# Cross-attention and a masked feed-forward on one core: the opening, the steps that turn x, and the end in another order

**Profiler page.** How to read it: one execution, slowest core, us unless ns; L and a number is a source line. 1 busy time by engine, 2 the same in 40 slices (tenths; PEclk the granted TensorE clock), 3 DMA queues, 4 the chain that set the end, 5 groups by cost and what they waited for, 6 DMA issues and landing times.

```text
span 1120.2 us, 15375 instructions
## 1 busy us (share of the span) xinstructions
PE 1075.8 (96%) x5568; PEld 898.9 (80%) x5568; DVE 798.8 (71%) x1366; ACT 546.0 (49%) x1060; POOL 245.3 (22%) x198
## 2 busy tenths in 40 slices
PE   5899999999999999978999999999999999997898
PEld 4778888888888888867788888888888888886787
DVE  6876666677676666697878676666667676668884
ACT  4564646454453646445554544645454544544410
POOL 3360404031130404032143120404030120403000
PEclk9999999999999999998999999999999999999999
DMA  6530302011020203002532020302011030201024
GB/s 206 179 94 1 94 0 82 12 42 52 0 94 0 94 0 137 13 11 85 170 113 95 1 94 0 94 0 94 0 47 47 0 94 0 84 0 39 1 75 150
DMA packets 49894, 66.93 MB, mean 60 GB/s; under 512 B 4176, under 2 KB 22096, under 8 KB 49872
## 3 DMA queue, kind: packets, MB, share of 16 engines
q1 hardware_dynamic: 49872, 66.64, 18.2%
HBM read 60.34 MB, written 6.29 MB: 59 GB/s over the span
## 4 chain that ended last, share of the span: by engine, by line
PE 86%; DVE 10%; ACT 2%; issue 1%; DMA 1%; POOL 0%; SPq 0%; ACTq 0%; DVEq 0%
PE ps L843 74%; PE ps L886 5%; PE ps L897 4%; PE ps L855 1%; PE ps L877 1%; DVE scoresT L675 1%; DVE probs L678 1%; DVE stats L611 1%; DVE probs L704 1%; DVE x_stage L640 1%; DMA wkv_stage<-wkv 1%; DVE row_max L680 1%; DVE acc L730 1%; DVE o_lo L594 0%; DVE q_lo L595 0%
## 5 line engine op out<-in xcount | busy, mean ns | idle before, releaser
L303 POOL TENSOR_TENSOR wo_lo<-wo_stage,wo_hi 128x512 fp32r<-128x512 f32 x64 | 81.3, 1303 | 682.3 <-ACT wo_hi L382 682.3
L843 PE MATMUL ps<-xT_hi,wq_hi 128*128 128x512 f32 x512 | 203.1, 397 | 1.8 <-DVE k_both L595 1.8
L843 PE MATMUL ps<-wo_hi,o_hi 128*128 128x512 f32 x512 | 199.9, 390 | 1.3 <-DVE o_lo L594 1.3
L843 PE MATMUL ps<-wo_lo,o_hi 128*128 128x512 f32 x512 | 199.8, 390 | 0.0
L843 PE MATMUL ps<-xT_lo,wq_hi 128*128 128x512 f32 x512 | 199.6, 390 | 0.0
L843 PE MATMUL ps<-wo_hi,o_lo 128*128 128x512 f32 x512 | 199.3, 389 | 0.0
L843 PE MATMUL ps<-xT_hi,wq_lo 128*128 128x512 f32 x512 | 199.2, 389 | 0.0
L595 DVE SCALAR_TENSOR_TENSOR q_lo<-ps,bias_now,q_hi 128x512 fp32r<-128x512 f32 x128 | 95.5, 750 | 133.6 <-ACT q_hi L382 133.5
L675 DVE TENSOR_TENSOR scoresT<-ps,scoresT 64x512 f32<-64x512 f32 x128 | 87.9, 687 | 93.4 <-ACT scoresT L382 91.4
L382 ACT ACTIVATE q_hi<-ps,bias_now 128x512 fp32r<-128x512 f32 x128 | 88.0, 689 | 117.9 <-PE ps L843 117.9
L843 PEld LDWEIGHTS ps<-xT_hi,wq_hi 128*128 128x128 f32 x512 | 96.2, 188 | 24.9 <-DVE k_both L595 2.0
(11 more groups left out here) (90 smaller groups left out, 1882.5 us busy)
## 6 DMA issues: line engine op xcount, KB each, us to landing
wo_stage<-wo SPq DMA_DIRECT2D x16, 1024.0 KB, 5.4
wq_stage<-wq SPq DMA_DIRECT2D x15, 1024.0 KB, 5.7
wkv_stage<-wkv SPq DMA_DIRECT2D x32, 256.0 KB, 5.0
acc<-x SPq DMA_DIRECT2D x4, 1024.0 KB, 5.7
x_stage<-x SPq DMA_DIRECT2D x3, 1024.0 KB, 7.0
wo_stage<-ctxT SPq DMA_DIRECT2D x8, 256.0 KB, 6.8
ctx_stage<-ctxT SPq DMA_DIRECT2D x8, 256.0 KB, 3.7
out<-acc SPq DMA_DIRECT2D x2, 1024.0 KB, 5.2
```

Source lines behind the costliest of these rows:

```text
L303: return nc.gpsimd.tensor_tensor(lo, stage, f32(hi), ALU.subtract)
L843: mm = nc.tensor.matmul(o, a, b, start=(3 * n + i == 0), stop=(3 * n + i == last))
```

**Starting point.**

| what | before |
|---|---|
| median of 3 runs | 1122.41 us |
| profiled execution, own time | 1122.0 us |
| span of its trace | 1120.2 us |
| TensorE matmul busy | 1075.8 us (96%) |
| VectorE, ScalarE, GpSimd busy | 798.8, 546.0, 245.3 us |
| chain that ended last | PE 86%, DVE 10%, ACT 2% |
| granted clock 62 to 500 us; 500 to 515 us | 1.00; 0.66 |
| 16 turns of x at 1050.12 us | 1.91 us |

**Reference program.**

```python
def _layernorm(x, axis=-1, eps=1e-05):
    m = jnp.mean(x, axis=axis, keepdims=True)
    v = jnp.var(x, axis=axis, keepdims=True)
    return (x - m) / jnp.sqrt(v + eps)

q = (query @ Wq + bq).reshape(B, L, NKV, G, HDIM)          # query = _layernorm(x)
k_, v_ = jnp.split(kv @ Wkv + bkv, 2, axis=-1)
scores = jnp.einsum('blkgd,bmkd->bkglm', q, k) * scale
attn = jax.nn.softmax(scores, axis=-1)
o = jnp.einsum('bkglm,bmkd->blkgd', attn, v).reshape(B, L, NHEAD * HDIM)
x = x + (o @ Wo + bo)
x = x + jnp.einsum('bsh,oh->bso', _layernorm(x), W * mask)
```

**Change tried.** x group 4, the first feed-forward block's, is turned inside step 30 as groups 2 and 3 are in steps 14 and 15, and that block's product runs at the head of step 31, ahead of its attention. The feed-forward order becomes groups 0, 2, 1, 3, their banks become [1, 2, 0, 3], and the third block is normalized into the weight's staging tile. In the steps that turn x, VectorE normalizes ahead of the first low part of q. GpSimd's list waits for `xn_done` (x normalized) or `turned_back` at several places. The mean and variance come from one instruction per tile in place of seven small ones per group. In the opening VectorE makes the first low part of wk, the root comes ahead of the wk copy, the first K product starts when two tiles of ctx are split, and x group 1 is turned ahead of the V product.

```diff
-    FFN_ORDER = [0, 2, 3, 1]
-    STAGED = [0, 1, 2, 3, 4, 7]
+    FFN_ORDER = [0, 2, 1, 3]
+    STAGED = [0, 1, 2, 3, 4, 6]
...
+        def normed_x(r):
+            return wq_stage if r == 6 else x_stage
...
-        LAST_TURNED = 2 * HALVES - 1
+        LAST_TURNED = 2 * HALVES
... GpSimd
-            wk_part(0)
-            pool.wait_ge(xn_done, NT)
+            pool.wait_ge(ctx_ready, 2)
             ctx_parts(0, (2, 3))
...
+            pool.wait_ge(turned_back, 2)
             acc_parts(0)
...
+            with pool.Fori(1, NKV - 1) as g:
+                wo_parts(g)
+                group(g + 1)
+            pool.wait_ge(xn_done, 3 * NT)
+            wo_parts(NKV - 1)
+            ctx_parts(2, (0,))
...
+            pool.wait_ge(xn_done, 5 * NT)
+            wo_parts(2 * NKV - 1)
             q01_part(2 * NKV)
             q23_part(2 * NKV)
... ScalarE, opening
+            roots(0)
             wk_hi_part(0)
-            roots(0)
... VectorE
-                nc.vector.tensor_tensor(mean[:, :], stats[:, :, 1], stats[:, :, 4], ALU.add)
-                nc.vector.tensor_tensor(gap[:, :], stats[:, :, 1], stats[:, :, 4], ALU.subtract)
-                nc.vector.tensor_tensor(var[:, :], stats[:, :, 2], stats[:, :, 5], ALU.add).then_inc(aggr_done, 1)
...
+                for j in range(NT):
+                    last = nc.vector.bn_aggr(moments[:, j, :], stats[:, j, :])
+                last.then_inc(aggr_done, 1)
+                dve.wait_ge(aggr_done, r + 1)
+                nc.vector.tensor_scalar(var[:, :], moments[:, :, 1], EPS, None, ALU.add).then_inc(var_done, 1)
...
+                if turning and n == 1:
+                    pT_lo_part(S, 0)
+                    pT_lo_part(S, 1)
+                if turning:
                     norm_stats(refill)
-                if more:
-                    k_lo_part(S + 1)
-                    q_lo_part(S + 1, 0)
-                if refill is not None:
+                k_lo_part(S + 1)
+                if turning:
                     normed(refill)
...
+                q_lo_part(S + 1, 0)
+                q_lo_part(S + 1, 1)
+                q_lo_part(S + 1, 2)
+                if turning:
+                    xT_lo_parts(refill)
...
+            def last_step(S):
+                norm_stats(5)
+                pT_lo_part(S, 0)
+                pT_lo_part(S, 1)
+                normed(5)
+                ffn_sums(4, (0, 1))
+                o_lo_parts(S)
+                ffn_sums(4, (2, 3))
+                xT_lo_parts(5, (0, 1))
+                norm_stats(6)
+                y_sum(S, HALVES - 1, 1, 0)
+                normed(6)
...
             norm_stats(0)
             normed(0)
+            dve.wait_ge(wk_hi_done, 1)
+            nc.vector.tensor_tensor(wkv_lo[:, 0, :, :], wkv_stage[:, 0, :, :], f32(wkv_hi[:, 0, :, :]),
+                                    ALU.subtract).then_inc(wk_ready, 1)
... TensorE
+            def proj_first_k():
+                for k in range(KT):
+                    pe.wait_ge(ctx_ready, max(2, k + 1))
+                    for i, (w, c) in enumerate(((wkv_hi, cT_hi), (wkv_hi, cT_lo), (wkv_lo, cT_hi))):
+                        mm = nc.tensor.matmul(bank(B_K), w[:, 0, k, :], c[:, k, 0:GT], start=(k == 0 and i == 0),
+                                              stop=(k == KT - 1 and i == 2))
+                mm.then_inc(k_mm, 1)
...
+            def last_step(S):
...
+                ffn(4)
+                for r in range(2):
+                    pe.wait_ge(pT_ready, S * 2 + (r + 1))
+                    pe.wait_ge(y_left, S * NT + (2 * r + 2))
+                    attend(r)
+                turn_x(5, tiles=(0, 1))
+                project_out(S, False)
+                turn_x(5, tiles=(2, 3))
+                ffn(5, (0, 1))
+                turn_x(6, (S + 1) * NT)
+                ffn(5, (2, 3))
+                ffn(6, (0, 1))
+                pe.wait_ge(xT_ready, 7 * NT)
+                turn_x(7)
+                ffn(6, (2, 3))
+                ffn(7)
...
             pe.wait_ge(k_ready, 2)
             proj_q(0, 3)
+            turn_x(1)
             pe.wait_ge(wv_ready, 1)
...
-            turn_x(1, first_scores=True)
```

More of the change, by code:

```diff
@@ L109, in xattn_ffn @@
         stats = sb("stats", [P, NT, 6])
-        mean, gap, var, root, guess, square, rstd = [
-            sb(n, [P, NT]) for n in ("mean", "gap", "var", "root", "guess", "square", "rstd")]
+        moments = sb("moments", [P, NT, 2])
+        var, root, guess, square, rstd = [
+            sb(n, [P, NT]) for n in ("var", "root", "guess", "square", "rstd")]
         ps = [ctx.enter_context(nc.psum_tensor(f"ps{b}", [P, 512], F32)) for b in range(8)]
@@ L228, in load_x @@
             def load_x(r):
-                sp.wait_ge(xT_mm, r * NT)
+                if r < 6:
+                    sp.wait_ge(xT_mm, r * NT)
+                else:
+                    sp.wait_ge(q23_ready, 2 * NKV + 1)
                 source = x_groups[r] if r < 4 else out_groups[FFN_ORDER[r - 4]]
-                sp.dma_start(x_stage[:, :, :], source).then_inc(x_loaded, 16)
+                sp.dma_start(normed_x(r)[:, :, :], source).then_inc(x_loaded, 16)
             def load_ctx(r, tiles=range(KT)):
@@ L247, in _ @@
             load_first()
-            load_ctx(1, (0, 1))
             load_x(1)
-            load_ctx(1, (2, 3))
+            load_ctx(1)
             sp.wait_ge(ctx_ready, 2 * KT)
@@ L282, in _ @@
             sp.dma_start(wo_stage[:, :, :], out_groups[FFN_ORDER[0]]).then_inc(rest_loaded, 16)
-            load_x(7)
+            load_x(6)
             for r in range(4, 8):
@@ L331, in wo_parts, with group @@
                 last.then_inc(wo_ready, 1)
+            def group(G):
+                wk_part(G)
+                q01_part(G)
+                q23_part(G)
+                wv_part(G)
             def ctx_parts(r, tiles=range(KT)):
@@ L354, in _ @@
             pool.wait_ge(bo_loaded, 16)
+            pool.wait_ge(turned_back, 2)
             acc_parts(0)
[L356 to L375, removed]
+            wo_parts(0)
+            group(1)
+            pool.wait_ge(turned_back, 4)
+            acc_parts(1)
+            with pool.Fori(1, NKV - 1) as g:
[4 more added lines that the diff above has]
+            ctx_parts(2, (0,))
+            wk_part(NKV)
+            ctx_parts(2, (1,))
+            q01_part(NKV)
+            q23_part(NKV)
+            ctx_parts(2, (2,))
+            wv_part(NKV)
+            ctx_parts(2, (3,))
+            pool.wait_ge(xn_done, 4 * NT)
+            ctx_parts(3)
+            wo_parts(NKV)
+            acc_parts(2)
+            group(NKV + 1)
+            pool.wait_ge(turned_back, 2 * STEPS + 4)
+            acc_parts(3)
+            with pool.Fori(NKV + 1, 2 * NKV - 1) as g:
+                wo_parts(g)
+                group(g + 1)
+            pool.wait_ge(xn_done, 5 * NT)
+            wo_parts(2 * NKV - 1)
             q01_part(2 * NKV)
@@ L426, in roots, with xT_hi_parts @@
                 nc.scalar.activation(root[:, :], var[:, :], ACT.Sqrt).then_inc(root_done, 1)
-            def xT_hi_parts(r):
-                for j in range(NT):
+            def xT_hi_parts(r, tiles=range(NT)):
+                for j in tiles:
                     act.wait_ge(xT_mm, r * NT + (j + 1))
@@ L489, in o_hi_parts, with step @@
                          bank(B_O[i]).rearrange("p (x l) -> p x l", l=L)).then_inc(o_hi_done, 1)
-            def step(S, G, n, more=True, refill=None):
-                turning = refill is not None and refill <= LAST_TURNED
+            def step(S, G, n, refill=None):
+                turning = refill is not None
+                new_ctx = turning and refill < 2 * HALVES
                 next_qkv = n == 0
-                next_kv = n == 0 and not (refill is not None and not turning)
-                if more:
-                    k_hi_part(S + 1, G + 1, 1 - n)
+                next_kv = n == 0 and not (turning and not new_ctx)
+                if new_ctx and n == 1:
+                    pT_hi_part(S, 0)
+                    pT_hi_part(S, 1)
+                k_hi_part(S + 1, G + 1, 1 - n)
+                if n == 0:
+                    wo_hi_part(G)
+                if turning:
+                    roots(refill)
+                if new_ctx:
+                    ctx_hi_parts(refill, (0,))
+                q_hi_part(S + 1, 0)
+                if next_kv:
+                    wk_hi_part(G + 1)
+                if new_ctx:
+                    ctx_hi_parts(refill, (1,))
+                q_hi_part(S + 1, 1)
+                if next_qkv:
+                    q01_hi_part(G + 1)
+                q_hi_part(S + 1, 2)
+                if turning:
+                    xT_hi_parts(refill)
+                    q_hi_part(S + 1, 3)
+                    o_hi_parts(S)
@@ new lines, in step @@
+                    q_hi_part(S + 1, 3)
+                if next_qkv:
+                    q23_hi_part(G + 1)
+                if new_ctx:
+                    ctx_hi_parts(refill, (2,))
```

(265 more changed lines are left out.)

50 lines of the change are left out of this document (4 added, 46 removed).

**Outcome.** Run time went down by 2.2%.

The changed kernel takes 1097.83 us (median of four runs, 1096.68 to 1098.06) against 1123.13 us before (median of four): the ratio is 0.978 with a 95% interval of 0.9765 to 0.9795. The profiled execution took 1097.7 us, its span is 1095.9 us.

What follows compares the result with a forecast made beforehand. TensorE was taken to bound the kernel, its matmuls filling 96% of the span. Gains of 10 + 4 + 4 + 3 + 4 = 25 us gave 1097 us, 1090 to 1106 eight times in ten.

Steps and rivals of the forecast that it cites:

- Step 14: Wait for normalized x falls from 9.38 us to under 1, and faster turns return about 2 more; 10 us won.
- eight slow operations: Step 14: eight small VectorE operations slowed beside GpSimd, at 1 us each, make up most of the 9.38 us wait.
- Step 15: TensorE's 2.4 us wait for normalized x in step 15; about 4 us won there.
- Step 30 and the end: Step 30: slow normalizing and the 4.19 us scores wait, 4 us with the clock; end: last softmax covered, 3 us.
- The wait for x behind the mask: Step 30: the mask still stands ahead, so a wait of 2 us stays.
- the waits that it named at the end: At the last softmax: 1.97, 1.27 and 0.37 us go, covered by the first feed-forward product; 3 us in all.
- The opening: Start: quicker small operation, root about 1.2 us earlier, first K product on two tiles, later softmax free of GpSimd; 4 us.
- the wait for the first scores: Opening: turning x ahead of the scores gives part of the gain back, since nothing then fills this wait.
- The way to the other side: Loop: held, reordered GpSimd delivers low parts late, 2 us wait in each of 16 groups, 1129 us; given little chance.

**Why the prediction was right, and which term missed.**

The main cause: in the steps that turn x, GpSimd ran its subtractions while VectorE normalized x, and seven of VectorE's small operations in step 14 then took 1.1 to 1.25 us each instead of about 0.17. TensorE waited for the result, 9.38 us in step 14, and turned x at a lower clock afterwards. The change holds GpSimd back by three waits until x is normalized, and that removes it: from the start of the statistics to the start of the last step of normalizing VectorE took 13.9 us in step 14 before (491.99 to 505.85) and 6.4 us with the three holds alone (494.10 to 500.50). The holds alone in the old kernel took it from 1122.01 to 1108.42 us; the new kernel without its holds took 1110.62 in place of 1097.83. So some 13 of the 25 us are the holds', shown from both sides.

Rows of the old kernel on which this and the points below rest: VectorE and GpSimd in step 14, then TensorE at the first probabilities, in steps 15 and 30 and at the end.

```profile
491.99 2.47 DVE L611 BATCH_NORM_STATS2 stats<-x_stage 128x6 f32<-128x512 f32 x4
...
494.89 1.25 DVE L616 TENSOR_TENSOR var<-stats 128x4 f32<-128x4 f32 x1
496.18 1.21 DVE L618 TENSOR_SCALAR mean<-mean 128x4 f32<-128x4 f32 x1
...
497.37 1.23 DVE L620 TENSOR_SCALAR var<-var 128x4 f32<-128x4 f32 x1
...
501.04 1.11 DVE L631 TENSOR_TENSOR square<-guess 128x4 f32<-128x4 f32 x1
502.18 1.19 DVE L633 TENSOR_TENSOR square<-square,var 128x4 f32<-128x4 f32 x1
...
504.64 1.18 DVE L637 TENSOR_TENSOR rstd<-guess,square 128x4 f32<-128x4 f32 x1
505.85 1.92 DVE L640 TENSOR_SCALAR x_stage<-x_stage,mean,rstd 128x512 f32<-128x512 f32 x4
...
493.58 5.00 POOL L303 TENSOR_TENSOR wo_lo<-wo_stage,wo_hi 128x512 fp32r<-128x512 f32 x4 [49.24 <-ACT wo_hi L382]
...
54.43 0.39 PE L897 MATMUL ps<-pT_hi,v_hi 64*128 64x256 f32 x2 [1.37 <-DVE pT_lo L715]
...
545.11 3.42 PE L855 MATMUL ps<-ident,x_stage 128*128 128x128 f32 x16 [2.48 <-DVE x_stage L640]
...
1024.36 0.50 PE L843 MATMUL ps<-xT_hi,wq_hi 128*128 128x512 f32 x1 [1.80 <-DVE k_both L595]
...
1054.00 0.39 PE L897 MATMUL ps<-pT_hi,v_hi 64*128 64x256 f32 x2 [1.97 <-issue]
...
1056.97 0.50 PE L843 MATMUL ps<-wo_hi,o_hi 128*128 128x512 f32 x1 [1.27 <-DVE o_lo L594]
```

- **Step 14, forecast 10 us: 11.0 measured** (from step 13's attention to step 14's, 47.5 to 36.5 us). The mechanism was as forecast: a wait of under 1 us (0.28) and turns in 2.00 us. The forecast counted eight slow operations; seven took over 1 us. Of the 11.0, 7.8 came with the holds alone; 3.2 went again when VectorE's seven operations and the later place of the normalizing were put back (1102.34 us for the whole kernel).
- **Step 15, forecast about 4 us: this is the term that missed; 1.8 measured** (step 14's attention to step 16's, 67.3 to 65.5 us). The 2.48 us wait for x did go, but a new one came. Held GpSimd worked through its low part of wo ahead of that of ctx, so a ctx transfer was issued late, ScalarE stood 2.10 us for it, and TensorE 1.55 us for ScalarE. The hold makes this wait only with x early: with the same holds and VectorE's part put back, TensorE came 3 us later and waited 0.18 us there. With the ctx part put first that wait was gone and the stretch took 63.8 us, 3.5 below the old one: nearly the forecast 4. The whole kernel then took 1094.95 us.
- **Step 30 and the end, forecast 4 + 3 us: 6.9 measured** (step 29's attention to the last matmul, 127.6 to 120.7 us). The 4.19 us wait for the scores went, and so did 1.80 us for k, which the forecast hadn't named. The wait for x behind the mask, forecast at 2 us, measured 2.47; it is new there, as the old kernel turned that group only at the end. The holds alone gave 5.0 of this stretch. How the forecast split it was not sound, though. Of the waits that it named at the end (1.97, 1.27 and 0.37 us, counted as 3, though they add up to 3.61) only the first went whole: 0.54 is left of the second, and TensorE's trace has no third there: the 0.37 us are a wait of VectorE for ScalarE. And I priced the feed-forward product at the head of the last step by the old wait of 1.97 us. With the attention put ahead of it, TensorE waited 8.5 us for the probabilities and the kernel took 1107.95 us. Moving x group 4's turn into step 30 and new statistics into VectorE's list would have cost more than 1.97 us, and the product covers that too.
- **The opening, forecast 4 us: 4.5 measured** (step 1's attention began at 83.6 us, not 88.1; the four traces with this opening have 82.8 to 84.3). TensorE began at 9.99 us where it began at 12.06, and two waits ahead of step 1, 1.37 us for the low part of the probabilities and 1.99 for that of q, went. As forecast, turning x early left the wait for the first scores uncovered: 4.19 us where it was 2.85. The parts of the opening weren't tried one by one.
- **The way to the other side**, low parts delivered late by a held GpSimd in every group of the loop, didn't come: the plain steps took 377.5 and 409.0 us in both kernels. It came once, in step 14, as the 1.55 us above.

That the sum came out within 1 us is in part luck: step 14 gave 1 us more than forecast and step 15 some 2 us less, and the terms of the end came near by errors that offset.

The Trainium skill, SBUF — State Buffer, section "Who interferes with whom", says that VectorE's second pair of SBUF ports is shared with GpSimd and locked for one of them at a time: a VectorE instruction with two SBUF inputs contends with a GpSimd instruction that reads SBUF, one in a two-port mode contends with GpSimd and whichever comes second is blocked for the other's whole instruction, and one with at most one SBUF input outside such a mode doesn't contend. The traces agree: without the holds, beside GpSimd's instructions of 1.28 us, a `tensor_tensor` on two SBUF tiles took 1.18 us, while the low part of k, whose first input is in PSUM, took its usual 0.86 us for two. A `tensor_scalar` took 1.20 us; whether it ran in a two-port mode no run here shows. Three small operations of the old step 14, also beside GpSimd or just behind it, took 0.15 or 0.16 us; each began within 0.1 us of the end of a slow one, and why they were spared wasn't tested.

**What to carry to other kernels.**

When small VectorE operations on a critical chain take as long as one GpSimd instruction each, find what GpSimd does there and ask whether it could start a few microseconds later; here an engine that is busy 22% of the span was held at the cost of one wait of 1.55 us. Then follow what the held engine releases: put first in its list what a transfer waits for. And price a product that covers a wait by the wait as it would be in the new order, not by the one in the old trace.

**What the runs showed of the hardware.**

Beside GpSimd, `bn_aggr` (0.38 us for four) and `reciprocal` (0.16 us) kept their time in the new kernel without its holds. So did `bn_stats`: 2.47 us for four, both there, with only its end beside GpSimd, and in step 30 of the old kernel, where GpSimd worked all the while. But `tensor_scalar` on a 128x4 tile went from 0.17 to 1.20 us. So the aggregating instruction is worth more beside GpSimd than alone: from the end of the statistics to the variance it took 1.7 us there, one small operation of 1.24 us included, where the seven old operations took 4.3; alone it is 0.6 against 0.9. Which of the 3.2 us that VectorE's part gave in step 14 belong to it and which to the new place of the normalizing wasn't separated.

What a short wait costs in clock differs from one trace to the next. After a wait of 1.91 us in step 14 the sixteen turns of x took 3.25 us with the three holds alone in the old kernel, and 2.45 us in the new kernel with VectorE's part put back. In step 30 they took 3.54 us after 2.47 us in the new kernel (granted clock 0.83 from 1000 to 1010 us) and 2.00 us after 2.48 us with GpSimd's ctx part put first (1.00). So a difference of 1 to 1.5 us in one trace isn't by itself the work of an edit.
